# A new fixed order of the same items in the node update of a two-layer graph network

## The diff under test

All four order strings are replaced. Each holds the same items as before; their sequence, and the point at which the cycle over the groups is cut into bodies, are new. Nothing else differs.

```diff
 UPDATE_TENSOR = order(
-    "attn:0+1 table:1-1 f1:6 gru:6-1 xmid:2-1 f1:7 f2:2 xmid:3-1 attn:1+1 f2:3 h2:0 h2:1 f2:4 attn:2+1 f2:5 h2:2 h2:3 "
-    "f2:6 gate:0 table:2-1 gate:1 O:0+1 O:1+1 gate:2 attn:3+1 O:2+1 gate:3 xmid:4-1 attn:4+1 table:3-1 O:3+1 attn:5+1 "
-    "h2:4 gate:4 h2:5 O:4+1 h2:6 attn:6+1 gate:5 O:5+1 h1:0+1 gate:6 h1:1+1 gate:7 gate:8 gate:9 gate:10 h1:2+1 h1:3+1 "
-    "O:6+1 gate:11 gru:0 table:4-1 xmid:5-1 f1:0+1 gru:1 gate:12 xmid:6-1 f1:1+1 h1:4+1 table:5-1 gru:2 table:6-1 "
-    "f1:2+1 gate:13 gate:14 gate:15 h1:5+1 h1:6+1 f1:3+1 f1:4+1 xmid:0 f2:0+1 gru:3 gru:4 f2:1+1 gru:5 xmid:1 f1:5+1 "
-    "table:0")
+    "gate:9-1 gate:10-1 gate:11-1 gru:0-1 gru:1-1 gate:12-1 f1:0 gate:13-1 h1:4 gate:14-1 gate:15-1 h1:5 gru:2-1 f1:1 "
+    "f1:2 h1:6 xmid:0-1 f1:3 f1:4 gru:3-1 gru:4-1 f1:5 xmid:1-1 xmid:2-1 f2:0 f2:1 attn:0+1 gru:5-1 table:0-1 "
+    "attn:1+1 f1:6 gru:6-1 f1:7 f2:2 h2:0 table:1-1 xmid:3-1 f2:3 table:2-1 attn:2+1 xmid:4-1 f2:4 h2:1 O:0+1 h2:2 "
+    "table:3-1 f2:5 O:1+1 attn:3+1 h2:3 f2:6 attn:4+1 gate:0 h2:4 table:4-1 xmid:5-1 gate:1 O:2+1 attn:5+1 O:3+1 h2:5 "
+    "gate:2 h1:0+1 gate:3 O:4+1 xmid:6-1 h2:6 O:5+1 gate:4 gate:5 attn:6+1 gate:6 table:5-1 gate:7 O:6+1 h1:1+1 "
+    "h1:2+1 table:6-1 gate:8 h1:3+1")
 
 UPDATE_SCALAR = order(
-    "relu:2 sigmoid:7-1 gru:2-1 h1:5 h1:6 tanh:3-1 relu:3 xmid:0-1 gru:3-1 gru:4-1 xmid:1-1 gru:5-1 relu:4 table:0-1 "
-    "relu:5 attn:0+1 relu:6 gru:6-1 table:1-1 relu:7 xmid:2-1 xmid:3-1 attn:1+1 h2:0 h2:1 attn:2+1 h2:2 h2:3 table:2-1 "
-    "attn:3+1 sigmoid:0 xmid:4-1 attn:4+1 sigmoid:1 table:3-1 attn:5+1 h2:4 h2:5 sigmoid:2 attn:6+1 h2:6 tanh:0 "
-    "sigmoid:3 h1:0+1 h1:1+1 tanh:1 sigmoid:4 sigmoid:5 h1:2+1 h1:3+1 gru:0 table:4-1 relu:0+1 xmid:5-1 gru:1 tanh:2 "
-    "xmid:6-1 table:5-1 sigmoid:6 table:6-1 relu:1+1 h1:4+1")
+    "h1:3 sigmoid:4-1 sigmoid:5-1 gru:0-1 tanh:2-1 relu:0 gru:1-1 sigmoid:6-1 h1:4 gru:2-1 sigmoid:7-1 h1:5 tanh:3-1 "
+    "relu:1 h1:6 xmid:0-1 relu:2 relu:3 gru:3-1 gru:4-1 relu:4 xmid:1-1 relu:5 xmid:2-1 attn:0+1 gru:5-1 gru:6-1 "
+    "table:0-1 attn:1+1 relu:6 relu:7 h2:0 xmid:3-1 table:1-1 attn:2+1 table:2-1 xmid:4-1 h2:1 table:3-1 h2:2 h2:3 "
+    "attn:3+1 attn:4+1 h2:4 xmid:5-1 table:4-1 attn:5+1 sigmoid:0 h2:5 sigmoid:1 h1:0+1 xmid:6-1 h2:6 tanh:0 "
+    "sigmoid:2 attn:6+1 table:5-1 sigmoid:3 h1:1+1 tanh:1 table:6-1 h1:2+1")
 
 UPDATE_VECTOR = order(
-    "mult:0+1 norm1:6 var3:0-1 blend:2-1 mult:1+1 var3:1-1 var3:2-1 reset:3-1 norm3:0-1 norm3:1-1 blend:3-1 norm3:2-1 "
-    "var2:0 var3:3-1 mult:2+1 var2:1 var3:4-1 norm3:3-1 norm2:0 var3:5-1 norm3:4-1 norm2:1 var3:6-1 var2:2 var2:3 "
-    "norm2:2 norm2:3 var2:4 mult:3+1 var2:5 mult:4+1 var2:6 norm2:4 mult:5+1 mult:6+1 var1:0+1 var1:1+1 norm2:5 "
-    "norm3:5-1 var1:2+1 norm2:6 reset:0 var1:3+1 norm1:0+1 norm1:1+1 norm1:2+1 norm1:3+1 norm3:6-1 blend:0 var1:4+1 "
-    "reset:1 var1:5+1 blend:1 norm1:4+1 var1:6+1 norm1:5+1 reset:2")
+    "var1:0 norm2:3-1 var2:5-1 var1:1 norm2:4-1 norm2:5-1 var2:6-1 norm1:0 var1:2 mult:6 norm1:1 norm2:6-1 var1:3 "
+    "var1:4 reset:0-1 norm1:2 var1:5 blend:0-1 norm1:3 var1:6 reset:1-1 norm1:4 blend:1-1 norm1:5 reset:2-1 var3:0-1 "
+    "norm1:6 mult:0+1 blend:2-1 mult:1+1 mult:2+1 var3:1-1 norm3:0-1 reset:3-1 var3:2-1 blend:3-1 norm3:1-1 mult:3+1 "
+    "norm3:2-1 var3:3-1 mult:4+1 var3:4-1 var2:0 norm3:3-1 var2:1 mult:5+1 var3:5-1 norm2:0 norm3:4-1 var3:6-1 "
+    "norm3:5-1 var2:2 norm2:1 norm2:2 norm3:6-1 var2:3 var2:4")
 
 UPDATE_POOL = order(
-    "rstd1:5 rstd1:6 rstd3:0-1 rstd3:1-1 resid:1 rstd3:2-1 resid:2 rstd2:0 resid:3 rstd3:3-1 rstd2:1 resid:4 rstd3:4-1 "
-    "rstd2:2 rstd2:3 resid:5 resid:6 rstd2:4 rstd3:5-1 bias:0+1 rstd2:5 bias:1+1 bias:2+1 bias:3+1 rstd2:6 rstd1:0+1 "
-    "bias:4+1 rstd3:6-1 rstd1:1+1 rstd1:2+1 rstd1:3+1 bias:5+1 bias:6+1 rstd1:4+1 resid:0+1")
+    "rstd2:2-1 bias:0 rstd2:3-1 bias:1 bias:2 bias:3 rstd2:4-1 bias:4 rstd1:0 rstd2:5-1 rstd1:1 rstd1:2 resid:0 "
+    "rstd2:6-1 rstd1:3 bias:5 bias:6 resid:1 rstd1:4 rstd1:5 rstd1:6 resid:2 rstd3:0-1 rstd3:1-1 rstd3:2-1 resid:3 "
+    "resid:4 rstd3:3-1 rstd3:4-1 resid:5 rstd2:0 rstd2:1 rstd3:5-1 resid:6 rstd3:6-1")
 
 TURNS = [s for s in in_order(UPDATE_TENSOR) if s[1] in ("attn", "h1", "h2", "gru", "xmid")]
 SUMS = [s for s in in_order(UPDATE_TENSOR) if s[1] in ("O", "f2", "table")]
```

## What the kernel has to compute

```python
        attn_out = jax.ops.segment_sum(msg, dst, num_segments=N)
        h = attn_out @ O_w + O_b
        h = x + h
        h = _layernorm(h, ln1_w, ln1_b)
        ffn = jax.nn.relu(h @ f1_w + f1_b) @ f2_w + f2_b
        h = _layernorm(h + ffn, ln2_w, ln2_b)
        gi = h @ gru_w_ih + gru_b_ih
        gh = h @ gru_w_hh + gru_b_hh
        gi_r, gi_z, gi_n = jnp.split(gi, 3, axis=-1)
        gh_r, gh_z, gh_n = jnp.split(gh, 3, axis=-1)
        r = jax.nn.sigmoid(gi_r + gh_r)
        z = jax.nn.sigmoid(gi_z + gh_z)
        n = jnp.tanh(gi_n + r * gh_n)
        return (1.0 - z) * n + z * h
...
        h = x @ W
        s = h @ a[:f_out]
        t = h @ a[f_out:]
...
    x = _layernorm(x + _L0_gnn_ref(x, edge_index, ...), axis=-1)
    x = _layernorm(x + _L1_gnn_ref(x, edge_index, L1_gnn_W, L1_gnn_a), axis=-1)
```

## Where the time went without the edit

| what | before |
|---|---|
| time, median of 3 (range) | 2316.64 us (2316.45 to 2316.88) |
| profiled execution: its own time, its span | 2318.76 us, 2316.8 us |
| TensorE matmul busy over the span | 2250.7 us (97%) |
| VectorE, ScalarE, GpSimd busy over the span | 1888.8, 1115.9, 721.3 us |
| update stage: first transpose of group 0, last table matmuls | 987.83 us, 1482.49 us |

### Its profile

How to read it: one execution, slowest core, us unless ns; L and a number is a source line. 1 busy time by engine, 2 the same in 40 slices (tenths; PEclk the granted TensorE clock), 3 DMA queues, 4 the chain that set the end, 5 groups by cost and what they waited for, 6 DMA issues and landing times.

```text
span 2316.8 us, 46009 instructions
## 1 busy us (share of the span) xinstructions
PE 2250.7 (97%) x16123; PEld 1624.2 (70%) x16123; DVE 1888.8 (82%) x2839; ACT 1115.9 (48%) x2019; POOL 721.3 (31%) x740
## 2 busy tenths in 40 slices
PE   7999969999999999989999999799999999999998
PEld 5777745555555555556666666488888888888887
DVE  8999977777777777577777776699989897989896
ACT  2444435455555555434444444576636363636362
POOL 5999931111111111054344443254202020202020
PEclk9999979999999999999999999899999999999999
DMA  2111133333333333440233110277564646465652
GB/s 82 46 48 48 36 100 129 131 155 135 129 148 140 129 138 152 153 144 20 80 106 98 65 48 25 70 166 131 106 140 97 132 100 128 99 130 104 124 111 69
DMA packets 416719, 242.86 MB, mean 105 GB/s; under 512 B 333872, under 2 KB 408368, under 8 KB 410320
## 3 DMA queue, kind: packets, MB, share of 16 engines
q1 hardware_dynamic: 408336, 231.40, 36.8%
q10 hardware_dynamic: 7056, 6.43, 0.8%
q0 software_dynamic: 1200, 3.28, 0.5%
HBM read 48.25 MB, written 112.48 MB: 69 GB/s over the span
## 4 chain that ended last, share of the span: by engine, by line
PE 83%; DVE 1%; DMA 1%; SPq 0%; issue 0%; ACT 0%; POOL 0%; POOLq 0%; ACTq 0%
PE b_pagg L1574 22%; PE d_acc L2062 11%; PE d_acc L2064 11%; PE d_acc L2063 11%; PE u_hf L697 11%; PE u_mo L681 7%; PE b_pcounts L1585 6%; PE u_tp L670 2%; PE u_tp L741 0%; PE d_acc L2050 0%; DMA u_agg<-agg 0%; DMA e_pair<-in_pairs,e_idx_now 0%; SPq L629 0%; DVE d_weights L1852 0%; DVE d_weights_low L1860 0%
## 5 line engine op out<-in xcount | busy, mean ns | idle before, releaser
L2062 PE MATMUL d_acc<-d_rows_high,d_weights_high 128*128 128x258 f16 x2401 | 658.4, 274 | 9.2 <-DVE d_weights_low L1860 6.3
L2064 PE MATMUL d_acc<-d_rows_high,d_weights_low 128*128 128x258 f16 x2401 | 657.6, 274 | 0.0
L2063 PE MATMUL d_acc<-d_rows_low,d_weights_high 128*128 128x258 f16 x2401 | 657.4, 274 | 0.0
L1574 PE MATMUL b_pagg<-x_parts,b_counts 128*128 128x512 f16 x2401 | 581.5, 379 | 0.0
L1613 ACT CAST b_counts<-b_pcounts 128x784 f16<-128x784 f32 x392 | 318.3, 812 | 296.4 <-PE b_pcounts L1585 293.3
L1946 ACT CAST d_weights_high<-d_weights 128x1792 f16<-128x1792 f32 (+1 forms) x175 | 289.1, 1655 | 314.1 <-DVE d_weights L1852 166.9
L1852 DVE SCALAR_TENSOR_TENSOR d_weights<-d_s_exp,d_t_cap,d_counts 128x896 f32<-128x896 f16 (+1 forms) x343 | 405.3, 1222 | 1.3 <-ACT d_s_exp L1909 1.3
L1860 DVE TENSOR_TENSOR d_weights_low<-d_weights,d_weights_high 128x1792 f16<-128x1792 f32 (+1 forms) x175 | 358.6, 2050 | 53.1 <-ACT d_weights_high L1946 53.1
L1160 DVE TENSOR_TENSOR b_lo_hot<-b_nodes,b_ends 128x1024 bf16<-128x1024 f16 x392 | 273.6, 698 | 115.3 <-PE b_pcounts L1585 112.5
L1574 PEld LDWEIGHTS b_pagg<-x_parts,b_counts 128*128 128x128 f16 x2401 | 213.8, 97 | 194.0 <-issue 1.1
L2062 PEld LDWEIGHTS d_acc<-d_rows_high,d_weights_high 128*128 128x128 f16 x2401 | 235.3, 98 | 40.3 <-issue 10.1
(11 more groups left out here) (196 smaller groups left out, 2795.0 us busy)
## 6 DMA issues: line engine op xcount, KB each, us to landing
edge_counts<-b_counts SPq DMA_DIRECT2D x49, 1568.0 KB, 5.2
node_table<-u_table SPq DMA_DIRECT2D x7, 903.0 KB, 4.7
qx<-in_x SPq DMA_DIRECT2D x49, 128.0 KB, 2.0
x_table<-x_tile ACTq DMA_DIRECT2D x49, 128.0 KB, 1.7
agg<-b_sums SPq DMA_DIRECT2D x49, 128.0 KB, 4.3
u_x<-x_table SPq DMA_DIRECT2D x7, 896.0 KB, 5.1
u_agg<-agg SPq DMA_DIRECT2D x7, 896.0 KB, 7.3
u_nodes<-in_x SPq DMA_DIRECT2D x7, 896.0 KB, 5.1
```

The costliest lines, as they stand in the source:

```text
L1574: last = nc.tensor.matmul(pagg[:, o, :], c16[:, o, hi, :], x1_parts[:, hi].rearrange("p m d -> p (m d)"), start=(hi == 0), stop=(hi == TIL ...
L2062: nc.tensor.matmul(acc[:, r, 0:HT], a, high[:, t, :], start=(t == 0), stop=False)
L2063: nc.tensor.matmul(acc[:, r, 0:HT], a, low[:, t, :], start=False, stop=False)
L2064: return nc.tensor.matmul(acc[:, r, 0:HT], b, high[:, t, :], start=False, stop=(t == TILES - 1))
```

## Forecast, written ahead of the run

TensorE was taken to bound the stage, so only fill and drain could gain: -3.8 - 1.7 + 2.7 = -2.8 us, drain nothing, plus 0.2 us for the middle, giving 2314.0 us, between 2309.5 and 2318.5.

## Timing with the edit

About level: a run takes 0.18% less time than it did.

| | before | after |
|---|---|---|
| time, median (range), 22 executions each | 2316.99 us (2315.4 to 2318.9) | 2313.3 us (2309.9 to 2315.3) |
| ratio after / before, 95% interval | | 0.9982 (0.9976 to 0.9989) |
| profiled execution: its own time, its span | 2318.76 us, 2316.8 us | 2315.33 us, 2313.3 us |
| TensorE matmul busy | 2250.7 us (97%) | 2249.5 us (97%) |

The kernel is 3.7 us faster, 0.16% by the medians and 0.18% by the ratio. One execution of the changed kernel took 3384 us and is left out of the range and the ratio.

A forecast was written before the change was run, and what follows sets the result against it.

The forecast's parts named there:

- within 0.2%: Forecast outcome for the whole kernel: time within 0.2% of before, given a chance of 0.61.
- faster by over 0.2%: Forecast outcome for the whole kernel: faster by more than 0.2%, given a chance of 0.26.
- The removed wait in the fill: Pipeline fill: normalising group 0's last tile first removes 3.8 us of TensorE waiting and, if the clock stays up, 1.7 us.
- The new waits in the fill: Pipeline fill: an earlier transpose on TensorE and extra VectorE work before the fourth sum delay the first hidden-layer matmul 2.7 us.
- The middle can only lose: Middle groups: TensorE never waits, so no group gets cheaper; followed waits have 0.4 us or more to spare; 0.2 us added.
- The drain: Pipeline drain: last update-gate blend gets one more sum ahead, but the last tile is turned earlier; counted as nothing.
- The opposite outcome: Slower, chance 0.13: a buffer hand-over 1 us late in each of six groups, clock falling behind waits; costs 8 us, 2322 us.

## Review

### Why the prediction was right

It named 2314.0 us, 2.6 us faster, with "within 0.2%" as the likeliest outcome; the change made the kernel 3.7 us faster, 2313.3 us, ratio 0.9982 (0.9976 to 0.9989). The direction, the size and the mechanism in the fill held; one step, on the middle, was wrong by 1.9 us (0.2 us of loss forecast, 1.7 us of gain measured), which the stated range was wide enough to take. The measured ratio lies within 0.2%, but its interval reaches beyond 0.9980, so the measurement does not settle whether "within 0.2%" or "faster by over 0.2%" came true.

**Main cause.** The new order loses less TensorE time at two places: 2.3 us in the fill of the pipeline (from the first transpose to the first second-layer matmul 26.4 us before, 24.1 us after, at equal work) and 1.7 us in the middle (from there to the last gate matmul 450.9 and 449.2 us), by the start times of the two profiled executions. In the fill TensorE no longer waits 3.8 us for the last normalised tile of group 0, which VectorE used to hold back behind a product that waited 6.1 us for a DMA. It waits earlier and in shorter pieces instead, so that tile is transposed only 0.6 us earlier; the other 1.7 us come from the matmuls behind it, which ran at a granted clock of 1.00 instead of 0.70. The place of that one normalisation is not the whole cause: with it put back behind the product in the changed kernel TensorE waited only 0.62 us there, and 1.5 of the 2.3 us stayed. A second profiled execution of the changed kernel has 24.2 us for the fill, and two variants of the kernel before that keep the old order there have 26.7 and 28.7 us. In the middle two late starts of TensorE, 0.35 us in every group, are gone; new ones of 0.34 us together in the third group take their share back.

**The removed wait in the fill: right.** It was put at 3.8 us of waiting and 1.7 us of slow matmuls, 5.5 us. With the normalisation put ahead of the product in the kernel before, and nothing else changed, the first second-layer matmul came 5.3 us earlier and the kernel took 2310.77 us, 6.1 us less. Part of that price depends on the rest of the order: with this alone put back in the changed kernel, it took 2314.01 us, only 0.7 us more and within the interval, because its TensorE asks for the tile when the DMA has nearly landed.

**The new waits in the fill: right in sum, by chance; half wrong in cause.** The first hidden-layer matmul was put 2.7 us later, because a product and two normalisations stand ahead of VectorE's fourth sum. It came 1.7 us later, 14.1 instead of 12.5 us behind the first transpose. The new fill costs 2.9 us against the old fill with the normalisation put first (24.1 against 21.2 us); what makes up the rest is the clock behind the new waits, which was not counted on this side: a variant with the same 14.1 us whose matmuls ran at the full clock had a fill of 22.4 us, 1.7 us less. Moving the product out of the way left the 14.1 us as it was, and so did two earlier normalisations on top. Moving two transposes ahead of the seventh O matmul on TensorE as well brought 13.2 us and a fill of 21.5 us. So the place of the transposes on TensorE held it as well as the order on VectorE; what that move does by itself was not tested.

**"The middle can only lose": wrong.** The step that failed is the reading that TensorE, with no wait listed from the second group to the last group's gates, was at its floor. The distance from one group to the next was 68.37 us and fell to 68.02 us. The old order started TensorE late twice in each group: a transpose by 0.16 us and hidden-layer matmuls by 0.20 us. The kernel's own waits and ScalarE's timeline give the reason: ScalarE had not yet emptied the transpose's bank, and was still copying the tile that the matmuls read. Both were shorter than the recorded length of a matmul, so records overlapped and neither the busy share (100% of these stretches) nor the list of waits showed them. With both items moved on TensorE, and ScalarE's copies put in the same order, the old kernel's distance fell to 68.05 us and it took 2314.2 us, 2.8 us less; without the exchange on ScalarE a new wait came in elsewhere, 68.69 us, and nothing was gained. The Trainium skill, page "Trainium Kernel Development and Optimization", section "Performance Expectations", warns that matmul busy time is a bad metric for how close a kernel is to roofline, because matmuls are pipelined; this trace agrees, with 0.35 us in each group hidden under a busy share of 100%.

**The drain: right.** It was counted as nothing and gave 0.2 us: waits of 1.9 and 1.8 us became one of 4.1 us, and the last rows were turned earlier. That is less than traces with the old order of the drain differ by (16.6 to 17.6 us). Not forecast was a loss behind the drain, 11.3 and 11.5 us in the two profiled executions of the changed kernel against 10.7 us before: TensorE's granted clock was 0.50 between 1485 and 1490 us, after waits, against 1.00 before.

**The opposite outcome**, 2322 us, rested on one hand-over that comes 1 us late in each of six groups. The changed kernel has late starts of 0.34 us together, in the third group only. They also show that not every wait of the new order had 0.4 us to spare, as the forecast for the middle assumed.

### What to carry to other kernels

On an engine that takes its work in a fixed order, look for an item that waits for a DMA and for what stands behind it on the same engine: a single swap, the waiting item behind the other, was worth 6.1 us in the old order, more than the whole new order; in the new order, where TensorE asks for the tile later, undoing it cost 0.7 us. Price such a move in the order in which it will run. Measure the pace of a saturated TensorE by the distance of starts from one group to the next, not by its busy share or its list of waits, which miss late starts shorter than a matmul's record. When an item is moved on one engine, move it on the engine that empties its bank as well: here the move alone gained nothing (68.69 us from group to group), and with the copies exchanged it gave 68.05 us.

### What the runs showed of the hardware that was not expected

**VectorE slowed by GpSimd.** Moving the normalisation forward also moved VectorE's folding of weights into a stretch in which GpSimd works, and the same instructions took longer. VectorE's timeline before:

```profile
1009.49 1.22 DVE L192 TENSOR_TENSOR gru<-gru,u_nT 128x1024 f32<-128x1024 f32 x1
1010.63 0.16 DVE L193 TENSOR_TENSOR brz<-bih,bhh 128x4 f32<-128x4 f32 x1
```

and after:

```profile
1004.64 1.75 DVE L192 TENSOR_TENSOR gru<-gru,u_nT 128x1024 f32<-128x1024 f32 x1
1006.31 0.68 DVE L193 TENSOR_TENSOR brz<-bih,bhh 128x4 f32<-128x4 f32 x1
```

while GpSimd's timeline after the change has

```profile
1004.40 0.91 POOL L852 TENSOR_TENSOR u_h_plus_bias<-u_h,rows 128x256 f32<-128x256 f32 x1
1005.38 1.59 POOL L854 TENSOR_TENSOR u_h_plus_bias<-u_h_plus_bias,rows 128x256 f32<-128x256 f32 x1
```

An addition of four columns took 0.68 us instead of 0.16 us. With the normalisation alone put back behind the product in the changed kernel, the same two instructions ran from 1008.84 us, when GpSimd had finished (1007.8 us), and took 1.22 and 0.16 us again. TensorE did not wait for it here: VectorE's next sum, at 1015.64 us, itself waited 0.68 us for TensorE. The Trainium skill, page "SBUF — State Buffer", section "SBUF: two separate sides", says that the two engines share a pair of ports which one of them holds for a whole instruction, and that a VectorE instruction with two inputs in SBUF and a GpSimd one that reads SBUF exclude each other; the trace agrees, with GpSimd too at 1.59 us instead of the usual 0.72 to 0.80 us.

**The same fill at two clocks.** The four matmuls of the first hidden-layer half start 14.1 us behind the stage's first transpose in both of two variants of the changed kernel, each after waits of about 1 us. In the one with the seventh message product moved forward on VectorE, TensorE's timeline has

```profile
999.84 1.77 PE L697 MATMUL u_hf<-u_h1T,f 128*128 128x448 f32 x4 [0.90 <-ACT u_h1T L767]
...
1005.12 4.68 PE L697 MATMUL u_hf<-u_h1T,f 128*128 128x448 f32 x12
1009.63 3.62 PE L681 MATMUL u_mo<-f,u_hiddenT 128*128 128x256 f32 x16
```

In the one with two normalisations moved as well the same four took 2.44 us, and the second layer began 25.6 us instead of 23.9 us behind the first transpose: 1.7 us from the clock alone (granted clock 0.66 between 1000 and 1005 us against 1.00), the lower of the levels 1.2 and 2.4 GHz against the higher. Their median times are nevertheless the same, 2310.72 and 2310.94 us. So one profiled execution decides no difference of 2 us in a stretch behind a wait. Among the executions of the changed kernel the time goes with the mean granted clock: 2309.9 to 2310.1 us for the three fastest, all at 0.989, 2315.2 to 2315.3 us for the four slowest, at 0.985 to 0.986. That spread, 5.4 us, is more than the 3.7 us of the change; what sets the clock in one execution stays open.
